# Last expert in two token halves, and transposes and bias products padded to 128 rows, with new order lists

## The diff under test

The last expert is computed in two halves of 256 tokens, each with its own gate, up, clip, gelu, product, down product and sum; its halves use the buffers of PSUM in turn. The maxima's parts are written into rows 32 to 35 of zeroed blocks of 128 (in the space of `acts`), so that each transpose has 128 columns of weights where it had 4. The routes stand in a zeroed block of 128 columns, and their transposes, copies and the bias products have 128 rows where they had 16; the down biases are loaded padded with zeros. GpSimd fills `acts` and `rt` with zeros at the start. All order lists are new. The diff is cut to its core.

```diff
...
 TENSOR_ORDER = """
-idle.0.2 idle.0.7 idle.0.3 xt.B q.B xt.A r.B k q.A r.A idle.0.6 v K.0 idle.0.2 pr.B.0 pr.B.1 K.1 M.0.0 M.0.1 M.0.2 pr.B.2
...
-rT.3 rT.2 U.5 bi.2 bi.3 G.5 D.0 D.1 D.2 U.6 U.7 G.6 G.7 U.8 U.9 D.3 D.4 G.8 G.9 D.5 U.10 U.11 G.10 D.6 D.7 G.11 U.12 U.13 D.8
-G.12 G.13 D.9 U.14 G.14 D.10 D.11 D.12 U.15 G.15 D.13 D.14 D.15
+idle.0.2 idle.0.7 idle.0.3 xt.B r.B xt.A q.B k q.A r.A idle.0.6 v K.0 pr.B.0 pr.B.1 K.1 idle.0.2 M.0.0 M.0.1 M.0.2 pr.B.2
...
+rT.3 bi.2 U.4 U.5 bi.3 G.5 D.0 D.1 D.2 G.6 D.3 U.6 U.7 G.7 G.8 U.8 U.9 D.4 G.9 D.5 G.10 G.11 U.10 U.11 D.6 D.7 U.12 U.13 D.8
+G.12 D.9 G.13 D.10 U.14 D.11 G.14 D.12 G.15.0 D.13 U.15.0 U.15.1 G.15.1 D.14 D.15.0 D.15.1
 """.split()
...
 SCALAR_ORDER = """
-xc.B xc.A q0.B k0 k1 q1.B vv Kl.0 q0.A pr.B.0 pr.B.1 Kl.1 q1.A pr.B.2 pr.B.3 pr.B.4 pr.B.5 pr.B.6 pr.B.7 pr.A.0 pr.A.1 pr.A.2
...
-RU.9 GL.6 GL.7 RG.8 RG.9 GL.8 GL.9 RU.10 RU.11 RG.10 GL.10 RG.11 RU.12 RU.13 GL.11 RG.12 RG.13 GL.12 GL.13 RU.14 RG.14 GL.14
-RU.15 RG.15 GL.15
+xc.B xc.A k0 q0.B k1 q1.B vv Kl.0 q0.A pr.B.0 pr.B.1 Kl.1 q1.A pr.B.2 pr.B.3 pr.B.4 pr.B.5 pr.B.6 pr.B.7 pr.A.0 pr.A.1 pr.A.2
...
+GL.6 RU.8 RU.9 RG.8 RG.9 GL.7 GL.8 GL.9 RU.10 RU.11 RG.10 RG.11 GL.10 GL.11 RU.12 RU.13 RG.12 GL.12 RG.13 GL.13 RU.14 RG.14
+GL.14 RG.15.0 GL.15.0 RU.15.0 RG.15.1 RU.15.1 GL.15.1
 """.split()
...
 VECTOR_ORDER = """
-st.B av.B st.A av.A xn.B xn.A qc.B qs.B qa.B kc ka qc.A kl ql.B k2 qs.A q2.B qa.A Kh.0 ql.A Kh.1 M.0.0 M.0.1 M.0.2 q2.A M.0.3
...
-M.2.7 M.3.0 M.3.1 M.3.2 M.3.3 M.3.4 M.3.5 wm wtop M.3.6 wsq cut.2 wsc M.3.7 M.4.0 M.4.1 M.4.2 M.4.3 M.5.0 cut.3 cut.4 lo.0
+st.B av.B st.A av.A xn.B xn.A qs.B qc.B kc qa.B ka qc.A kl ql.B k2 qs.A q2.B qa.A Kh.0 ql.A Kh.1 M.0.0 M.0.1 M.0.2 M.0.3 q2.A
...
+M.2.7 M.3.0 M.3.1 M.3.2 M.3.3 M.3.4 wm cut.2 M.3.5 M.3.6 M.3.7 wtop wsq cut.3 wsc M.4.0 M.4.1 M.4.2 M.4.3 M.5.0 cut.4 lo.0
...
-AD.11 AC.14 AD.12 AD.13 AC.15 AD.14 AD.15
...
+AD.11 AD.12 AC.14 AD.13 AC.15.0 AD.14 AC.15.1 AD.15.0 AD.15.1
 """.split()
...
 POOL_ORDER = """
-pw.B pw.A pad ones sel.0.0.0 sel.0.0.1 sel.0.1.0 sel.0.1.1 root hi.0 hi.1 hi.2 hi.3 sel.1.0.0 sel.1.0.1 sel.1.1.0 hi.4 hi.5
...
+pw.B pad zr pw.A ones zm sel.0.0.0 sel.0.0.1 sel.0.1.0 sel.0.1.1 root hi.0 sel.1.0.0 hi.1 hi.2 hi.3 hi.4 hi.5 bl sel.1.0.1
...
+hi.7 rs.2 x2l.2 rs.3 MN.0 MN.1 MN.2 MN.3 MN.4 MN.5 MN.6 MN.7 MN.8 MN.9 MN.10 MN.11 MN.12 MN.13 MN.14 MN.15.0 MN.15.1
 """.split()
...
+LAST_PARTS = 2
+
+
+def bank_of(e, part):
+    return e + part if e == E - 1 else e
+
+
+def columns_of(e, part):
+    if e == E - 1:
+        return slice(S // LAST_PARTS * part, S // LAST_PARTS * (part + 1))
+    return TOKENS[part]
+
 
 def turns(e, part=None):
 
+    if e == E - 1:
+        return len(PARTS) + e - SPLIT + 1 + part
     if e >= SPLIT:
         return len(PARTS) + e - SPLIT + 1
...
 def last_of_bank(e, part):
 
+    if e == E - 1:
+        return turns(e - 2 + part)
     if e >= SPLIT:
         return turns(e - 2)
     return turns(e, part) - 2 if SPLIT > 1 and turns(e, part) > 2 else 0
...
-        negmax, mcast = sb("negmax", [P, 2 * NT, 2, NG]), sb("mcast", [P, 2 * NT, 2, 2, NG], BF16)
+        negmax = sb("negmax", [P, 2 * NT, 2, NG])
...
-        rt, rtT = sb("rt", [P, NT, E]), sb("rtT", [E, NT, P])
+        rt, rtT = sb("rt", [P, NT, P]), sb("rtT", [P, NT, P])
 
         RING = 4
         glu, low, acts = (sb(n, [P, RING, S]) for n in ("glu", "low", "acts"))
+        mcast = acts[:].bitcast(BF16).rearrange("p r (n g q) -> p (r n) g q", g=NG, q=P)
...
+            def zero_maxima():
+                pool.first(g.memset(acts[:], 0.0)).then_inc(rows_zero, 1)
+
+            def zero_routes():
+                pool.first(g.memset(rt[:], 0.0)).then_inc(routes_zero, 1)
...
-            def clip(e):
-
-                pool.wait_ge(low_done, turns(e))
-                pool.first(g.tensor_scalar(low[:, e % RING], low[:, e % RING], 2 * LIMIT, None, ALU.min)).then_inc(clip_done, 1)
-
-            stages = {"pw": first_deviation, "ones": upper_ones, "bl": bias_limits, "root": weights_root, "hi": high_weights, "pad": pad_logits, "sel": select, "rs": deviation, "x2l": low_inputs, "MN": clip}
+            def clip(e, part=None):
+
+                pool.wait_ge(low_done, turns(e, part))
+                at = columns_of(e, part)
+                pool.first(g.tensor_scalar(low[:, e % RING, at], low[:, e % RING, at], 2 * LIMIT, None, ALU.min)).then_inc(clip_done, 1)
...
-                    last = pe.first(mm(x_bank[0][MAX_ROW:MAX_ROW + MAX_ROWS, cols(g)], mcast[:, n, :, :, g].rearrange("p h c -> p (h c)"), ident_bf[:],
-                              start=True, stop=True))
+                    last = pe.first(mm(x_bank[0][:, cols(g)], mcast[:, n, g, :], ident_bf[:], start=True, stop=True))
...
-                pe.first(nc.tensor.transpose(x_bank[t % 2][0:E, 0:P], rt[:, t, :], ident[:])).then_inc(x_fill[t % 2], 1)
+                pe.first(nc.tensor.transpose(x_bank[t % 2][:, 0:P], rt[:, t, :], ident[:])).then_inc(x_fill[t % 2], 1)
...
-                first_products(e, 0, ps_s[:, e % 2, :], TOKENS[part]).then_inc(gate_mm, 1)
+                first_products(e, 0, ps_s[:, bank_of(e, part) % 2, :], columns_of(e, part)).then_inc(gate_mm, 1)
             def up(e, part=None):
+                pe.wait_ge(low_w, e // 2 + 1)
...
-                first_products(e, 1, ps_s[:, 2 + e % 2, :], TOKENS[part]).then_inc(up_mm, 1)
-
-            def down_product(e):
-                pe.wait_ge(act_done, e + 1)
+                first_products(e, 1, ps_s[:, 2 + bank_of(e, part) % 2, :], columns_of(e, part)).then_inc(up_mm, 1)
+
+            def down_product(e, part=None):
+                pe.wait_ge(act_done, e + 1 + (part or 0))
                 if e == 0:
...
-                    pe.wait_ge(acc_done, e - RING + 1)
-                for i in range(NT):
-                    last = pe.first(mm(down_bank[e % 4][:, cols(i)], acts[:, e % RING, cols(i)], dn_s[:, e, :], start=True, stop=True))
+                    pe.wait_ge(acc_done, bank_of(e, part) - RING + 1)
+                for i in range(NT) if part is None else HALF_TILES["AB"[part]]:
+                    last = pe.first(mm(down_bank[bank_of(e, part) % 4][:, cols(i)], acts[:, e % RING, cols(i)], dn_s[:, e, :], start=True, stop=True))
                 last.then_inc(down_mm, 1)
...
-                act.first(a.activation(rtT[:, t, :], x_bank[t % 2][0:E, 0:P], ACT.Copy)).then_inc(x_read[t % 2], 1)
+                act.first(a.activation(rtT[:, t, :], x_bank[t % 2][:, 0:P], ACT.Copy)).then_inc(x_read[t % 2], 1)
...
-                dve.first(v.tensor_copy(mcast[:, n, :, 0, :], negmax[:, n])).then_inc(mh_done, 1)
+                dve.wait_ge(rows_zero, 1)
+                rows = mcast[:, n, :, MAX_ROW:MAX_ROW + MAX_ROWS].rearrange("p g (h c) -> p c h g", c=2)
+                dve.first(v.tensor_copy(rows[:, 0], negmax[:, n])).then_inc(mh_done, 1)
                 dve.wait_ge(mh_done, n + 1)
-                dve.first(v.tensor_tensor(mcast[:, n, :, 1, :], negmax[:, n], mcast[:, n, :, 0, :], ALU.subtract)).then_inc(ml_done, 1)
+                dve.first(v.tensor_tensor(rows[:, 1], negmax[:, n], rows[:, 0], ALU.subtract)).then_inc(ml_done, 1)
...
-                dve.first(v.tensor_scalar(rt[:, t, :], wsel[:, t, :], lrec[:, t, :], None, ALU.mult)).then_inc(rt_done, 1)
+                dve.wait_ge(routes_zero, 1)
+
+                dve.first(v.tensor_scalar(rt[:, t, 0:E], wsel[:, t, :], lrec[:, t, :], None, ALU.mult)).then_inc(rt_done, 1)
...
-            def gated(e):
-
-                dve.wait_ge(glu_done, e + 1)
-                dve.wait_ge(clip_done, e + 1)
+            def gated(e, part=None):
+
+                dve.wait_ge(glu_done, e + 1 + (part or 0))
+                dve.wait_ge(clip_done, e + 1 + (part or 0))
+                at = columns_of(e, part)
                 if e >= RING:
                     dve.wait_ge(down_mm, e - RING + 1)
-                dve.first(v.scalar_tensor_tensor(out=acts[:, e % RING], in0=low[:, e % RING], scalar=LIMIT + 1.0, in1=glu[:, e % RING],
+                dve.first(v.scalar_tensor_tensor(out=acts[:, e % RING, at], in0=low[:, e % RING, at], scalar=LIMIT + 1.0, in1=glu[:, e % RING, at],
                                        op0=ALU.subtract, op1=ALU.mult)).then_inc(act_done, 1)
 
...
```

More of the change, by code:

```diff
@@ L63 @@
 TENSOR_ORDER = """
-idle.0.2 idle.0.7 idle.0.3 xt.B q.B xt.A r.B k q.A r.A idle.0.6 v K.0 idle.0.2 pr.B.0 pr.B.1 K.1 M.0.0 M.0.1 M.0.2 pr.B.2
-pr.B.3 M.0.3 pr.B.4 pr.B.5 M.0.4 M.0.5 pr.B.6 pr.B.7 pr.A.0 M.0.6 pr.A.1 M.0.7 pr.A.2 pr.A.3 M.1.0 M.1.1 pr.A.4 M.1.2 pr.A.5
-T.0 M.1.3 pr.A.6 M.1.4 pr.A.7 M.1.5 M.1.6 idle.0.1 S.0.3.0 S.0.3.1 M.1.7 M.2.0 S.0.0.0 S.0.0.1 M.2.1 S.0.1.0 M.2.2 S.0.1.1
-M.2.3 T.1 S.0.2.0 M.2.4 S.0.2.1 M.2.5 gr.0 M.2.6 M.2.7 S.1.3.0 S.1.3.1 M.3.0 gr.1 M.3.1 M.3.2 S.1.0.0 S.1.0.1 M.3.3 M.3.4 gr.2
@@ L68 @@
[L68 to L72, removed]
@@ L73 @@
-U.2.1 rT.0 G.2.1 idle.4.2 G.3.1 U.3.1 U.0.2 lg.3 G.0.2 U.1.2 bi.0 rT.1 U.2.2 G.1.2 bi.1 G.2.2 idle.4.4 U.3.2 U.4 G.3.2 G.4
```

(97 more changed lines are left out.)

## What the kernel has to compute

```python
def block(x):                                   # x: (8, 512, 128)
    x = x + attention(layernorm(x))             # 16 heads of 8, 4 key/value heads, rotary, causal softmax, wo
    return x + experts(layernorm(x))

def experts(x):                                 # 16 experts, 4 chosen for each token
    logits = x @ router_w + router_b
    topv, topi = top_k(logits, 4)
    scores = scatter(softmax(topv), topi)       # (tokens, 16), zero where not chosen
    gu = einsum('th,ehf->tef', x, gate_up_proj) + gate_up_bias
    gate, up = minimum(gu[..., ::2], 7), clip(gu[..., 1::2], -7, 7)
    act = (up + 1) * gate * sigmoid(1.702 * gate)
    out = einsum('tei,eih->teh', act, down_proj) + down_bias
    return einsum('te,teh->th', scores, out)
```

## The kernel as it stood

| what | value |
|---|---|
| time, median of 2 runs | 110.95 us (110.62 to 111.28) |
| the profiled execution | 111.28 us, span 109.7 us on its slowest core (core 4; the cores' spans 107.7 to 109.7 us) |
| busy, share of the span | TensorE 91%, VectorE 80%, ScalarE 73%, GpSimd 54% |
| chain that ended last, by engine | TensorE 57%, VectorE 17%, ScalarE 10%, DMA 7% |
| TensorE busy, 16 to 25 us / 25 to 37 / 37 to 49 | 8.69 / 12.00 / 11.72 us |
| TensorE busy, 67 to 77 us / 77 to 101 / 101 to 109.7 | 9.33 / 24.00 / 3.74 us |
| mean granted TensorE clock of the cores | 0.987 to 0.997 |

### One profiled run, no edit

One profiled execution on the slowest core, in us unless ns is written; L12 is line 12 of the kernel. 1 busy time (PEld: TensorE's weight loads), 2 busy tenths in 40 slices (PEclk: granted clock), 3 DMA queues, 4 the chain that ended last, 5 costly groups with the idle time before them and its releaser, 6 DMA issues.

```text
span 109.7 us, 2292 instructions; the slowest of 8 cores (107.7 to 109.7 us)
## 1 busy us (share of the span) xinstructions
PE 99.8 (91%) x778; PEld 64.0 (58%) x782; DVE 87.8 (80%) x264; ACT 80.0 (73%) x165; POOL 59.1 (54%) x72
## 2 busy tenths in 40 slices
PE   4989779999999999999999999999999999999740
PEld 1356646765665463634436577764957766777630
DVE  0581999999996699999826188886998999889980
ACT  4001486668986396999976699999999999994700
POOL 6880000002140399999997423299299939965500
PEclk9999999999999999999999999999999999999998
DMA  1989998700000000000000000000000000000003
GB/s 41 136 214 302 340 358 249 277 36 0 3 6 0 0 0 0 9 0 0 0 0 0 6 0 0 3 0 6 0 0 0 0 0 6 3 0 3 0 0 96
DMA packets 2748, 5.74 MB, mean 52 GB/s; under 512 B 672, under 2 KB 2096, under 8 KB 2480
## 3 DMA queue, kind: packets, MB, share of 16 engines
q1 hardware_dynamic: 2736, 5.60, 18.1%
HBM read 5.33 MB, written 0.26 MB: 51 GB/s over the span
## 4 chain that ended last, share of the span: by engine, by line
PE 57%; DVE 17%; ACT 10%; DMA 7%; issue 3%; POOL 2%; SPq 1%; DVEq 0%; ACTq 0%
PE ps_s L636 14%; DMA con<-consts 7%; PE ps_m L689 7%; DVE negmax L939 6%; PE ps_o L568 5%; PE ps_s L554 5%; PE ps_s L507 4%; PE ps_m L528 4%; PE ps_x L689 3%; PE ps_o L689 3%; ACT low L800 3%; ACT glu L791 3%; DVE gu_lo L931 2%; PE ps_s L528 2%; PE ps_x L621 2%
## 5 line engine op out<-in xcount | busy, mean ns | idle before, releaser
L426 POOL TENSOR_SCALAR low<-low 128x512 f32<-128x512 f32 x16 | 25.4, 1585 | 10.9 <-ACT low L800 10.0
L756 ACT ACTIVATE probs<-ps_s 128x512 f32<-128x512 f32 x40 | 21.5, 601 | 2.3 <-PE ps_s L554 2.1
L411 POOL TENSOR_SCALAR_AFFINE_SELECT probs<-probs 128x512 f32<-128x512 f32 x16 | 9.8, 636 | 22.2 <-ACT probs L756 22.1
L636 PE MATMUL ps_s<-x2hl,gu_hi 128*128 128x512 f16 (+2 forms) x96 | 21.0, 309 | 0.3 <-DVE x2hl L900 0.3
L939 DVE TENSOR_REDUCE negmax<-ps_m 128x1 f32<-128x512 f32 (+3 forms) x30 | 18.0, 632 | 0.0
L800 ACT ACTIVATE low<-ps_s,up_b,w_neg 128x512 f32<-128x512 f32 (+2 forms) x24 | 14.7, 643 | 1.6 <-PE ps_s L636 1.6
L636 PE MATMUL ps_s<-x2hl,gu_lo 128*128 128x512 f16 (+2 forms) x48 | 14.5, 308 | 0.0
L791 ACT ACTIVATE glu<-ps_s,gate_b,w_neg 128x512 f32<-128x512 f32 (+2 forms) x24 | 14.4, 638 | 0.0
L401 POOL TENSOR_SCALAR gu_hi<-gu_s,w_scale 128x512 f16<-128x512 f32 x8 | 13.2, 1658 | 0.6 <-DVE w_scale L924 0.6
L554 PE MATMUL ps_s<-Qs,Ks 128*128 128x512 bf16 x40 | 12.4, 380 | 0.0
L1019 DVE SCALAR_TENSOR_TENSOR acts<-low,glu 128x512 f32<-128x512 f32 x16 | 10.9, 709 | 1.5 <-ACT glu L805 1.5
(11 more groups left out here) (174 smaller groups left out, 187.7 us busy)
## 6 DMA issues: line engine op xcount, KB each, us to landing
gu_s<-gate_up SPq DMA_DIRECT2D x1, 2048.0 KB, 17.5
dn_s<-down SPq DMA_DIRECT2D x1, 1024.0 KB, 16.6
selq_s<-sel_q SPq DMA_DIRECT2D x1, 768.0 KB, 9.6
con<-consts SPq DMA_DIRECT2D x1, 384.5 KB, 8.0
X<-x SPq DMA_DIRECT2D x2, 128.0 KB, 2.8
con_a<-consts_a SPq DMA_DIRECT2D x1, 256.0 KB, 8.2
out<-y_out SPq DMA_DIRECT2D x4, 64.0 KB, 1.6
selk_s<-sel_k SPq DMA_DIRECT2D x1, 192.0 KB, 8.2
```

Source lines behind the costliest of these rows:

```text
L426: pool.first(g.tensor_scalar(low[:, e % RING], low[:, e % RING], 2 * LIMIT, None, ALU.min)).then_inc(clip_done, 1)
L636: last = pe.first(mm(bank[:, at], w[:, e, which, :], x2hl[:, xp, at], start=(k == 0), stop=(k == 2)))
L756: act.first(a.activation(probs[:, slot(t, j), kk, half, :], ps_s[:, s % SCORE_BANKS, :], ACT.Exp)).then_inc(exp_done, 1)
```

## A guess before measuring

The last expert's chain across ScalarE, GpSimd, VectorE and TensorE was taken as the bound where the change acts. 110.95 - 0.8 (halves) - 0.2 (keys) + 0.3 (padding) = 110.25, forecast as 110.2 us; range 108.7 to 111.4 us.

## Timing with the edit

New time over old: 1.018, so slower.

The kernel became slower: 112.81 us median (111.71 to 113.03) against 110.64 us (110.36 to 111.28) of the kernel before, ratio 1.018 (95% interval 1.015 to 1.021). The profiled execution took 112.56 us; its span is that of core 0. These lines are from the page after: span, busy time, and the granted TensorE clock in 40 slices.

What follows compares the result with a forecast made beforehand.

Steps and rivals of the forecast that it cites:

- the zero fills fall largely into idle time of GpSimd: At the program's start, GpSimd's zero fills were claimed to run mostly while it is idle; no time was added.
- The last expert in halves: At the program's end, each step of the last expert's chain takes about half; gain 0.5 to 1.2 us, middle 0.8.
- The padded transposes: The maxima's 32 transpose loads grow from 4 to 128 columns, at most 25 ns each, partly hidden; 0.3 us added.
- The middle: The middle of the program, its order new in many places, was counted as unchanged, give or take 1 us.
- My rival: In the middle, the new order makes VectorE wait for maxima or their copies, costing 1.5 us: 111.7 us; no separate chance.
- The keys' chain: At the start, key products move ahead of the queries' sum on VectorE; up to 0.43 us gained, counted as 0.2 us.

## Afterwards

### Why the prediction was wrong

The forecast was 110.2 us, 0.7 us below the 110.95 us then known of the kernel before, which took 110.64 us beside the changed one; the changed kernel took 112.81 us.

**The step that failed: "the zero fills fall largely into idle time of GpSimd".** The two fills had no term in the sum. GpSimd was indeed idle, but VectorE was not. The 1.80 us fill of 128x2048 elements began at 8.43 us on the slowest core, while one of VectorE's normalisations of the second half of the tokens (128x128, 0.34 us undisturbed) was already held by a selection of GpSimd; that instruction took 2.51 us and ended with the fill. TensorE waited 1.77 us for it, and then ran from 11 to 14 us at 1.2 GHz in place of 2.4. This is the main cause, shown from both sides: the fill alone, added to the kernel before, made it 112.91 us, and the changed kernel with the fill made to wait for the normalisation took 110.30 us. With products that keep TensorE busy in the wait the clock stayed up and the kernel took 111.61 us: of 2.5 us about 1.2 is the clock and 1.3 the delay. The slowest of eight cores counts, so it did not help that one core escaped with a span of 107.8 us. The smaller fill, of the routes (128x512, 0.52 us), did the same to the normalisations of the half that is worked first: on four of the eight cores they took up to 0.70 us. No run moved that fill by itself.

The profile before held the warning: in it the two normalisations took 1.47 us together on one core, under two selections of GpSimd of 1.29 us together. The Trainium skill states, under "SBUF — State Buffer", section "Who interferes with whom", that VectorE in a two-port mode, which `tensor_scalar` can enter, and GpSimd contend for one shared pair of ports, which one of them has for a whole instruction while the other fully blocks. The trace agrees: 2.51 us, ending 0.08 us behind the fill. The Trainium skill says in the same section of "SBUF — State Buffer" that the one which issues first gets the pair. The trace differs in this: the row of the normalisation begins at 7.81 us, before that of the fill at 8.43 us, and yet the fill went first on seven of the eight cores. The Trainium skill also says in that section of "SBUF — State Buffer" that an instruction of VectorE with at most one SBUF input, outside those modes, does not contend with GpSimd. The trace agrees: a rotary product, of one operand in PSUM and one table in SBUF, took its usual 0.42 us at 9.38 us on the core that escaped, in the middle of the fill (8.07 to 9.95 us).

**The last expert in halves: the gain came, not every step of it.** I counted 0.5 to 1.2 us, middle 0.8. From the first load for the down products to the end it took 32.8 us before (109.7 - 76.9) and 32.1 us after (111.0 - 78.9), and so on every core: 0.7 us. The way was the forecast one: counted from that load, the first half's down product began 0.56 us earlier (at 27.30 against 27.86 us) and the first output tile 0.66 us earlier. But half a step took more than half the time: relu, clip and product 0.56, 0.84 and 0.43 us, where I counted 0.4, 0.75 and 0.35. And the first half's down product did not start while that of expert 14 still ran: TensorE waited 0.57 us for it, and 0.69 us more for the second half's, whose product on VectorE came behind the four sums of expert 14 (1.12 us). No run took the halves from the new order of that stage.

**The padded transposes: wrong sign.** I added 0.3 us for longer weight loads, reckoned from their durations alone. With halves and new order kept, the kernel without padding took 110.85 us, and 110.30 us with padding and the late fill: the padding gives 0.55 us. The loads of 128 columns do take longer (98 ns against 84), but at one group they started together with the product ahead, while those of 4 columns started 0.31 us behind its start. From the start of that product to the next one behind the transposes, four of a core's eight groups are 0.19 us shorter with padding and the others change by 0.05 us or less. Why the short loads start late is not shown, and no run padded the routes without the maxima.

**The middle: within the 1 us left for it.** From the first mask product to the first load for the down products it took 60.6 us before (76.90 - 16.28), 60.8 us with padding and late fill (76.45 - 15.62), 61.5 us without padding (77.21 - 15.68); the cores of one kernel agree within 0.15 us. So the new order costs about 0.9 us there, and the padding takes back 0.7; no run undid the order alone. My rival, 1.5 us lost there by the new order, was thus real in part, but it is not what made the kernel slower.

**The keys' chain, 0.2 us: not shown.** The first mask product starts at 14.35 to 16.28 us on the cores before, and at 14.65 to 15.62 us with the late fill; the spread is larger than the term.

The sum of the other terms was near the mark, but by luck: with the fill out of the way the kernel took 110.30 us, since two errors nearly cancel, the padding with the wrong sign and the 0.9 us of the new order, counted at nothing.

### What to carry to other kernels

Idle time of GpSimd is free only if no instruction of VectorE that can be held by it runs at that time: look for what VectorE has to do there, and for an instruction that already takes more than twice its shortest time (0.76 to 0.79 us against 0.34 in the kernel before). A fill needed much later gets a wait that keeps it behind the urgent work. In a start stage a short wait of TensorE can cost twice, by the delay and by the clock behind it.

### What was not expected of the hardware

One instruction of VectorE of 0.34 us became 2.51 us under a 1.80 us fill and a selection ahead of it, or took 0.76 us where it went ahead of the fill; cores of one execution differ in this. The delay lowered TensorE's granted clock only on some: in the profiled execution of the changed kernel the cores with waits of 1.8 and 2.1 us for that normalisation fell to 0.50 of full speed (1.2 GHz), and the cores with waits of 1.0 to 1.6 us stayed at 1.00. In four groups of eight, weight loads of 4 columns (84 ns each) delayed TensorE more than those of 128 columns (98 ns each).
